# A transformer block on one core: products put next to their own kind, and the constants of the feed-forward part made weight by weight

## What was changed

Three things are done. In every block, `Mix` of the sequence before moves from the end of the block before to the start of the block, directly ahead of `S1` and `Turn4`; `Shift` goes directly behind `Turn2` (into other columns of `bank_mix`, with waits that keep the readers and writers of this bank apart). `XVal`, `XTurn`, `Up` and `Down` are placed anew around them; the number of these steps stays. In group 0 the constants are made for one weight at a time: the scale rows of the first weight are transposed in a step of their own, the rows of u are turned in the third block by transposes out of `x1_norm`, the absolute values of the second weight come later, and the ternary weights of the first weight (`Ternary`, 0) move into group 1. The order of the tail is rewritten in the same manner. Blocks 2 and 3, the insertions of group 0 and group 1, and the functions (removed lines of lists and of `scales` stand in the kernel above; blocks 0 and 1 are rearranged in the same way):

```diff
...
     block2 = [
+        (-1, "Keep", 0), (-2, "Store", 1),
+        (0, "Mix", 0, 0), (0, "Mix", 0, 1), (0, "Evict", 0), (0, "S1", 2), (0, "Turn4", 0), (0, "ResBias", 1),
+        (-1, "Turn3", 1), (-1, "NtHigh", 1),
+        (0, "Max", 2, 0), (-1, "NtLow", 1), (0, "Norm4", 0),
         (1, "XProj", 2), (1, "Bias", 2),
+        (-1, "LowRank"), (-1, "LowHigh"), (0, "Max", 2, 1), (-1, "LowLow"),
+        (1, "XProj", 3), (1, "Bias", 3),
+        (0, "Turn2", 0), (0, "Shift", 2), (0, "MaxRow", 2), (0, "ShiftLoad", 2),
+        (0, "AttnHigh", 0), (0, "AttnLow", 0),
+        (0, "S2", 1), (0, "Exp", 1, 0), (0, "Exp", 1, 1), (1, "StackQ", 0), (1, "StackK", 0),
+        (-1, "Up", 0), (-1, "Relu", 0), (-1, "Square", 0),
+        (0, "Out", 0), (0, "OutSum", 0), (2, "XNorm"), (-1, "SqLow", 0),
         (-1, "Up", 1), (-1, "Relu", 1), (-1, "Square", 1),
     ]
     block3 = [
+        (0, "Mix", 1, 0), (0, "Mix", 1, 1), (0, "Evict", 1), (0, "S1", 3), (0, "Turn4", 1),
         (0, "Max", 3, 0), (0, "Norm4", 1),
+        (-1, "Up", 2), (-1, "Relu", 2), (-1, "Square", 2), (0, "Max", 3, 1), (-1, "SqLow", 1),
+        (-1, "Up", 3), (-1, "Relu", 3), (-1, "Square", 3), (-1, "SqLow", 2),
+        (-1, "Up", 4), (-1, "Relu", 4), (-1, "Square", 4),
+        (0, "Turn2", 1), (0, "Shift", 3), (0, "MaxRow", 3), (0, "ShiftLoad", 3),
+        (0, "AttnHigh", 1), (0, "AttnLow", 1), (-1, "SqLow", 3),
         (0, "S2", 2), (0, "Exp", 2, 0), (0, "Exp", 2, 1),
+        (1, "XVal", 0), (1, "ValSum", 0),
+        (0, "Out", 1), (0, "OutSum", 1), (0, "Stats2", 0), (0, "Rstd2", 0), (1, "Load", 0),
+        (-1, "Up", 5), (-1, "Relu", 5), (-1, "Square", 5),
+        (1, "XVal", 1), (1, "ValSum", 1), (0, "Norm2", 0),
     ]
...
+        block1 = [step for step in block1 if step[1] not in ("XTurn", "XTHigh", "XTLow", "XLoad")]
+        at = block1.index((0, "ValSum", 3))
+        block1[at:at] = [(0, "XVal", 3)]
+        at = block1.index((0, "Shift", 1))
         block1[at:at] = [(0, "Sums", 0)]
+        block1 += [(0, "RowScale")]
+        at = block2.index((0, "S1", 2))
+        block2[at:at] = [(0, "Absolute", 1), (0, "ChunkSums", 1)]
+        at = block2.index((1, "StackQ", 0))
+        block2[at:at] = [(0, "Signs", 0)]
         at = block2.index((0, "AttnLow", 0)) + 1
         block2[at:at] = [(0, "OverHalf", 0)]
+        at = block2.index((1, "XProj", 2))
+        block2[at:at] = [(0, "Sums", 1)]
+        at = block2.index((0, "AttnLow", 0))
+        block2[at:at] = [(0, "Scales", 0)]
+        at = block2.index((0, "Signs", 0))
+        block2[at:at] = [(0, "Sums", 2), (0, "RowsHigh")]
+        block2 += [(0, "OverHalf", 1), (0, "RowsLow"), (0, "Signs", 1)]
+        at = block3.index((0, "Turn2", 1))
+        block3[at:at] = [(0, "Sums", 3)]
         at = block3.index((0, "AttnLow", 1)) + 1
+        block3[at:at] = [(0, "Scales", 1), (0, "LowWeights")]
     if before == 1:
         at = block0.index((-1, "AttnLow", 2)) + 1
         block0[at:at] = [(-1, "OverHalf", 2)]
         at = block0.index((-1, "OutSum", 2)) + 1
         block0[at:at] = [(-1, "OverHalf", 3)]
+        at = block0.index((0, "ResBias", 0)) + 1
+        block0[at:at] = [(-1, "Ternary", 0)]
         block0 += [(-1, "Ternary", 1)]
...
+                if step == 1:
+                    pe.wait_ge(row_scaled, 2)
+                    for u in range(HC):
+                        pe.transpose(bank_f[:, u // 4, (u % 4) * P:(u % 4 + 1) * P], scale_row[:, u * P:(u + 1) * P], ident[:, :])
+                    pe.wait_ge(low_loaded, 16 * LOW_LOADS)
+                    for c in range(DC):
+                        mm = pe.matmul(bank_f[:, 0, FV_COL + c * RANK:FV_COL + (c + 1) * RANK], v_in[:, c * P:(c + 1) * P],
+                                       fb_in[:, :], start=True, stop=True)
+                    mm.then_inc(sums_made, 1)
+                    return
                 if step == 2:
                     pe.wait_ge(u_scaled, 2)
                     for u in range(HC):
-                        mm = pe.matmul(bank_f[:, u // 4, (u % 4) * P:(u % 4 + 1) * P],
-                                       pj_part[:, u // 2, (u % 2) * P:(u % 2 + 1) * P], ident[:, :], start=True, stop=True)
+                        mm = pe.transpose(bank_f[:, u // 4, (u % 4) * P:(u % 4 + 1) * P], u_copies[:, u * P:(u + 1) * P], ident[:, :])
                     mm.then_inc(sums_made, 1)
                     return
                 pe.wait_ge(parts_added, 5)
-                pe.wait_ge(row_scaled, 2)
-                pe.matmul(bank_f[:, 0, 0:D], ones[:, :], pj_part[:, 0, :], start=True, stop=True)
-                for u in range(HC):
-                    pe.matmul(bank_f[:, 0, D + u:D + u + 1], scale_row[:, u * P:(u + 1) * P], ident[:, 0:1], start=True, stop=True)
-                pe.wait_ge(low_loaded, 16 * LOW_LOADS)
-                for c in range(DC):
-                    mm = pe.matmul(bank_f[:, 0, FV_COL + c * RANK:FV_COL + (c + 1) * RANK], v_in[:, c * P:(c + 1) * P],
-                                   fb_in[:, :], start=True, stop=True)
-                mm.then_inc(sums_made, 1)
+                pe.wait_ge(low_made, 1)
+                pe.matmul(bank_f[:, 0, 0:D], ones[:, :], pj_part[:, 0, :], start=True, stop=True).then_inc(sums_made, 1)
...
-                    pe.wait_ge(xt_lo_made, 2 * g + 1)
+                    pe.wait_ge(vals_made, SG * g)
...
             def shift(g, b):
                 pe.wait_ge(max_taken, 2 * (SG * g + b + 1))
-                need(pe, x1_made, SG * g + b - 1)
-                pe.transpose(bank_mix[:, 0:P], maxima[:, b, :], ident[:, :]).then_inc(max_turned, 1)
+                if b == 1 and first_group(g):
+                    pe.wait_ge(max_rows_made, 1)
+                pe.transpose(bank_mix[:, D:D + P], maxima[:, b, :], ident[:, :]).then_inc(max_turned, 1)
...
                     pe.wait_ge(vals_made, n + 1)
-                    if b == SG - 1 and last_group(g):
-                        pe.wait_ge(x1_made, n)
-                    else:
-                        pe.wait_ge(max_rows_made, n + 2)
+                    need(pe, x1_made, n)
...
             def out_proj(g, b):
                 pe.wait_ge(at_lo_made, SG * g + b + 1)
+                if b < 2 or not last_group(g):
+                    pe.wait_ge(max_rows_made, SG * g + b + 3)
...
-                act.activation(max_rows[:, cols], bank_mix[0:HEADS, 0:P], ACT.Copy).then_inc(max_rows_made, 1)
+                act.activation(max_rows[:, cols], bank_mix[0:HEADS, D:D + P], ACT.Copy).then_inc(max_rows_made, 1)
...
             def attn_high(g, b):
                 act.wait_ge(attn_turned, SG * g + b + 1)
+                if b < 2 or not last_group(g):
+                    act.wait_ge(max_turned, SG * g + b + 3)
...
+            def scales(g, step):
+                if step == 0:
+                    dve.wait_ge(sums_made, 2)
+                    dve.tensor_copy(fc_scale[:, :].rearrange("p (a n) -> p a n", a=2), bank_f[:, :, 0:512:P])
...
+                    dve.tensor_tensor(u_copies.rearrange("p (h a r) -> p h a r", h=HC, r=RANK),
+                                      u_cols[:, :, :].unsqueeze(2).to_broadcast([P, HC, P // RANK, RANK]),
+                                      fc_inverse[:, :].unsqueeze(2).unsqueeze(3).to_broadcast([P, HC, P // RANK, RANK]),
+                                      ALU.mult).then_inc(u_scaled, 1)
...
+                    return
+                dve.wait_ge(sums_made, 4)
+                dve.tensor_scalar(pj_scale[:, :], bank_f[:, 0, 0:D], 1.0 / HID, SCALE_MIN, ALU.mult, ALU.max
+                                  ).then_inc(sums_read, 1)
+                dve.wait_ge(sums_read, 2)
                 dve.tensor_scalar(pj_half[:, :], pj_scale[:, :], 0.5, None, ALU.mult).then_inc(row_scaled, 1)
```

More of the change, by code:

```diff
@@ L66, in period @@
         (-2, "Keep", 1),
[L67 to L80, removed]
+        (-1, "Mix", 2, 0), (-1, "Mix", 2, 1), (-1, "Evict", 2), (0, "S1", 0), (-1, "Turn4", 2),
+        (0, "Max", 0, 0), (-1, "Norm4", 2), (-2, "SqLow", 4),
+        (0, "XVal", 2), (0, "ValSum", 2), (0, "Max", 0, 1),
@@ new lines, in period @@
+        (-2, "Up", 6), (-2, "Relu", 6), (-2, "Square", 6),
+        (-2, "Up", 7), (-2, "Relu", 7), (-2, "Square", 7), (-2, "SqLow", 5),
+        (-1, "Turn3", 0), (1, "XTurn", 0), (-1, "NtHigh", 0),
+        (-1, "Turn2", 2), (0, "Shift", 0), (0, "MaxRow", 0), (0, "ShiftLoad", 0),
+        (-1, "AttnHigh", 2), (-2, "SqLow", 6), (-1, "AttnLow", 2), (1, "XTHigh", 0), (-2, "SqLow", 7), (-1, "NtLow", 0),
+        (-1, "S2", 3), (-1, "Exp", 3, 0), (-1, "Exp", 3, 1), (0, "ResBias", 0),
+        (-2, "Down", 0), (-2, "Gain", 0), (-2, "Sum", 0), (1, "XTLow", 0),
@@ L81, in period @@
+        (-1, "Out", 2), (-1, "OutSum", 2),
         (-2, "Down", 1), (-2, "Gain", 1), (-2, "Sum", 1),
-        (0, "StackQ", 1), (0, "StackK", 1), (-2, "Store", 0), (2, "XLoad"),
+        (0, "XVal", 3),
+        (0, "StackQ", 1), (0, "StackK", 1), (-2, "Store", 0),
     ]
     block1 = [
```

(123 more changed lines are left out.)

## What the kernel has to compute

```python
x = x + tanh(g_xattn) * attention(value=ctx, key=ctx, query=layernorm(x), mask)   # 16 heads of depth 16
# feed-forward, 256 -> 1024 -> 256
def bitlinear(x, w):
    scale = clip(mean(abs(w), axis=1), 1e-5)
    return x @ (clip(round(w / scale), -1, 1) * scale).T
n = layernorm(x)
h = bitlinear(n, w_fc) + gate * (n @ v.T @ fast_b.T @ u.T)                        # rank 16
x = x + tanh(g_ffn) * bitlinear(relu(h) ** 2, w_proj)
```

## The kernel as it stood

| what | before |
|---|---|
| time, median of 3 runs | 470.59 us (468.71 to 470.74) |
| time of the profiled execution | 470.53 us |
| its span | 468.7 us |
| PE busy | 427.0 us (91%) |
| DVE, ACT, POOL busy | 292.4, 252.2, 189.9 us |
| PE busy in 0-25, 25-50, 50-75 us | 10.85, 21.17, 22.84 of 25 us |
| granted clock in 0-25, 25-50, 50-75 us | 0.88, 0.84, 0.73 |
| PE busy in 200-250, 250-300, 300-350 us | 49.61, 49.61, 49.57 of 50 us, clock 1.00 |
| PE busy in 400-435, 435-469 us | 31.14 of 35, 27.39 of 34 us |
| PE waits of Shift for DVE (L690 on L1082) | 4.5 us in 9 waits |

### Its profile

How to read it: one execution, slowest core, us unless ns; L and a number is a source line. 1 busy time by engine, 2 the same in 40 slices (tenths; PEclk the granted TensorE clock), 3 DMA queues, 4 the chain that set the end, 5 groups by cost and what they waited for, 6 DMA issues and landing times.

```text
span 468.7 us, 13099 instructions
## 1 busy us (share of the span) xinstructions
PE 427.0 (91%) x4950; PEld 354.6 (76%) x4950; DVE 292.4 (62%) x620; ACT 252.2 (54%) x408; POOL 189.9 (41%) x208
## 2 busy tenths in 40 slices
PE   2588897879999999999999999999999999798986
PEld 2386686657888778987788788878897778677885
DVE  7554669626865677556964695568755564555544
ACT  3235532536854676457735675467645771477724
POOL 6113911513624353525425353334351443235544
PEclk9859777989999999999999999999999999999999
DMA  6681111141103410151115110331112101300010
GB/s 198 167 276 42 52 24 25 25 130 32 50 13 103 111 32 25 40 169 36 36 27 160 42 45 14 101 110 27 24 44 79 37 31 37 84 2 2 24 40 29
DMA packets 31386, 29.85 MB, mean 64 GB/s; under 512 B 6108, under 2 KB 28756, under 8 KB 31340
## 3 DMA queue, kind: packets, MB, share of 16 engines
q1 hardware_dynamic: 31084, 28.70, 21.9%
q10 hardware_dynamic: 256, 0.52, 0.4%
HBM read 16.34 MB, written 4.21 MB: 44 GB/s over the span
## 4 chain that ended last, share of the span: by engine, by line
PE 73%; issue 10%; DVE 6%; ACT 6%; POOL 2%; DMA 1%; ACTq 0%; SPq 0%; POOLq 0%; DVEq 0%
PE bank_f L783 12%; PE bank_x L654 8%; PE bank_mix L719 7%; PE bank_score L683 7%; PE bank_score L703 6%; PE bank_f L810 5%; PE bank_f L811 5%; PE bank_mix L591 5%; PE bank_x L591 3%; PE bank_mix L726 3%; PE bank_f L786 3%; ACT relu L931 2%; PE bank_f L591 2%; PE bank_mix L732 1%; DMA c_in<-in_ctx_t 1%
## 5 line engine op out<-in xcount | busy, mean ns | idle before, releaser
L1060 DVE TENSOR_REDUCE maxima<-bank_score 128x8 f32<-128x1024 f32 x64 | 78.0, 1220 | 50.6 <-PE bank_score L683 50.6
L1189 POOL TENSOR_TENSOR square<-relu 128x512 f32<-128x512 f32 (+1 forms) x72 | 74.9, 1043 | 83.5 <-ACT relu L931 80.8
L889 ACT ACTIVATE probs<-bank_score 128x1024 f32<-128x1024 f32 x64 | 62.0, 1020 | 17.9 <-PE bank_score L703 17.9
L931 ACT ACTIVATE relu<-bank_f,fc_scale 128x512 f32<-128x512 f32 (+1 forms) x72 | 45.5, 632 | 31.7 <-PE bank_f L786 31.7
L1117 DVE TENSOR_TENSOR sq_lo<-square,sq_hi 128x512 fp32r<-128x512 f32 (+1 forms) x72 | 46.0, 651 | 22.6 <-POOL square L1189 22.5
L1195 POOL TENSOR_TENSOR kept<-y,kept 128x256 f32<-128x256 f32 x32 | 23.7, 740 | 88.6 <-DVE y L1123 88.5
L810 PE MATMUL bank_f<-pj_tern,sq_hi 128*128 128x256 f32 x200 | 50.5, 291 | 0.0
L811 PE MATMUL bank_f<-pj_tern,sq_lo 128*128 128x256 f32 x200 | 48.5, 281 | 0.0
L683 PE MATMUL bank_score<-k_stack,q_stack 17*128 17x128 f32 x1024 | 40.1, 295 | 9.0 <-DMA q_stack<-qk 5.7
L683 PEld LDWEIGHTS bank_score<-k_stack,q_stack 17*128 17x128 f32 x1024 | 33.8, 196 | 17.0 <-issue 9.1
L783 PE MATMUL bank_f<-nt_hi,fc_tern 128*128 128x512 f32 (+1 forms) x144 | 46.4, 403 | 0.0
(11 more groups left out here) (160 smaller groups left out, 872.6 us busy)
## 6 DMA issues: line engine op xcount, KB each, us to landing
x_in<-in_x SPq DMA_DIRECT2D x8, 512.0 KB, 3.9
c_in<-in_ctx_t SPq DMA_DIRECT2D x8, 512.0 KB, 4.7
res<-in_x SPq DMA_DIRECT2D x16, 256.0 KB, 2.8
out_x<-kept SPq DMA_DIRECT2D x16, 256.0 KB, 2.3
q_stack<-qk SPq DMA_DIRECT2D x112, 32.0 KB, 2.0
k_stack<-qk SPq DMA_DIRECT2D x112, 32.0 KB
q_stack<-max_rows SPq DMA_DIRECT2D x128, 2.0 KB
fc_in<-in_w_fc_t SPq DMA_DIRECT2D x1, 1024.0 KB, 5.4
```

The costliest lines, as they stand in the source:

```text
L889: act.activation(probs[:, 8 * t:8 * (t + 1), :].rearrange("p h t -> p (h t)"), bank_score[:, 2 * t:2 * t + 2, :].rearrange("p r n -> p (r ...
L931: act.activation(relu[:, u % 2, cols], bank_f[:, u % 2, 0:cols.stop - cols.start], ACT.Relu, scale=fc_scale[:, u:u + 1]).then_inc(relu_mad ...
L1060: dve.tensor_reduce(maxima[:, b, 0:HEADS].rearrange("p (j r) -> p r j", r=QUARTERS)[:, 2 * t:2 * t + 2, :], bank_score[:, 2 * t:2 * t + 2, ...
L1189: pool.tensor_tensor(square[:, u % 2, cols], relu[:, u % 2, cols], relu[:, u % 2, cols], ALU.mult).then_inc(square_made, 1)
```

## On the chip

Slower: a run takes 3.6% more time than it did.

The changed kernel takes 486.54 us (median of 4 runs, 483.04 to 490.1) against 469.92 us before (median of 4, 468.71 to 470.74): ratio 1.0356, 95% interval 1.0276 to 1.0436. It is slower by 16.6 us. One of the four executions of the first experiment (468.1 us) ran in a slower state of the chip and is left out of its ratio.

A forecast was written before the change was run, and what follows sets the result against it. TensorE was taken to bound the kernel, so only shorter product streams or fewer stalls in the first and last groups could help. 5 + 2.5 + 2 + 1.5 = 11 us gave 459.5 us, range 451 to 467 us.

The forecast's parts named there:

- the first groups: From 75 to 100 us PE's queue is thin; moving Mix, Shift and the ternary weights gives chains more room: 2 us.
- the switches of kind: Mix directly ahead of S1 saves one way out and one way in for each of 32 sequences: 5 us counted, 7 at most.
- the waits of Shift: Shift behind Turn2 saves a smaller switch and most of its 4.5 us wait, some returning for both maxima: 2.5 us.
- The bound: TensorE bounds the kernel: in the middle groups it is busy 49.6 of 50 us at the full clock.
- u's rows: Turning u's rows by transposes halves the 16 instructions, which took 3.8 us: 1.5 us.
- the tail: The end of the kernel, which the prediction left unchanged and gave no gain.
- The rival that was named: AttnHigh waits for Shift, Shift for both maxima: 0.5 us in 32 blocks, 16 us, ending at 481; slower: chance 0.09.

The follow-up runs named there:

- the first experiment: The changed kernel with XStats and XRstd of group g+2 alone moved from the second block to the third, behind AttnLow of sequence 0: 459.66 us, ratio to before 0.9794.

## Afterwards

### Why the prediction was wrong

- **The measured outcome.** The forecast was 459.5 us, faster by 11 us; measured were 486.54 us against 469.92 us. The main cause is one step of VectorE's queue that the forecast did not price: `XStats`, the first reading of `x_in` of the group after next, was moved ahead of the residual sum of sequence 3, while the load of `x_in` kept its place behind 16 stack loads in SyncE's queue. In five groups VectorE stood 4.2 to 5.5 us at this step (24.1 us with the first load of the kernel), the residual sum came late, Mix waited 17.7 us for it, and in the 8.3 us behind each long stall the granted clock of TensorE was 0.50 to 0.62. With `XStats` put behind `AttnLow` in the third block, and all else of the change kept, the kernel took 459.66 us; with the load issued from ScalarE's queue instead, 458.02 us; with `XStats` put early in the kernel before, alone, that kernel took 519.14 us.

- **The step that failed.** The prediction said that moving Mix, Shift and the ternary weights "gives the chains more room" in the first groups, and elsewhere it priced only the switches of kind and the waits of Shift; a new stall of TensorE behind VectorE in the middle groups stood at nothing in its sum, and its rival priced one only at Shift, for the maxima. It went through what PE's order gains and did not go through VectorE's queue step by step, where the change had put a wait for a DMA ahead of work that PE needs. The move of `XStats` is named neither in the prediction nor in the description of the change. The trace of the kernel before had what was needed: VectorE wrote the residual sum of sequence 3 at 197.15 us, `x_in` was issued only at 201.08 us and read at 211.08 us. A reader put ahead of that sum, some 14 us earlier, stands there before its load is even issued.

- **The bound.** That PE bounds the middle groups, at 49.6 of 50 us busy, was right, and it means that a new stall is paid in full, and again in clock: 14.8 us of waits and 12.4 us of longer busy time for the same 4934 products make up 27.2 of the 27.8 us between the spans of the changed kernel and of the one with `XStats` put later.

- **The sum of the gains (11 us forecast).** With `XStats` put later, the rest of the change gained 9.5 us (459.66 against 469.16 us for the kernel before, measured beside it), nearly the forecast sum. That it comes so near is partly luck, for its parts came out otherwise, as the next points show; none of them was run by itself.

- **The switches of kind (5 us forecast).** The rows bear the mechanism out. With `XStats` put later, it is 1.01 us from the start of Mix to that of S1 (204.18 to 205.19 us), just what it was from Mix to its successor before (212.69 to 213.70 us), and 0.33 us from the single product ahead of Mix to Mix (203.85 to 204.18 us), as from the one ahead of S1 before. One way out (0.12 us) and one way in (0.10 us) are thus gone in each sequence, and passing from one kind of strips to the other costs nothing that shows: by these distances an estimate of 7 us in 32 sequences, the upper figure that the prediction named.

- **Shift (2.5 us forecast).** Its waits for VectorE went from 4.5 to 1.4 us. In the middle groups 16 sequences take 196.46 us instead of 202.14 us, 0.36 us less for each; the switches are 0.22 us of it by the estimate above, and how much of the rest is Shift's stays open.

- **The first groups and u's rows (2 and 1.5 us forecast), the tail (nothing).** With `XStats` put later, S1 of the ninth sequence starts 8.0 us earlier than before; eight sequences at 0.36 us would give 2.9 us of it, so some 5 us are left for the first groups (an estimate). The products that turn u's rows went from 3.8 us (16 of 431 ns) to 1.1 us (8 of 279 ns) of busy time, at a granted clock of 0.50 before and 1.00 after; whether the end moved by it was not run. The prediction counted nothing for the tail, whose order the change rewrites; the last two groups with the tail got longer, from S1 of the 25th sequence to the end 141.7 us instead of 140.1 us.

- **The rival that was named** (Turn2 followed at once by Shift, which needs both maxima, and AttnHigh waiting for Shift: 481 us) gave nearly the measured time by another mechanism: Shift waited 1.4 us for the maxima in the whole run. A time that fits does not show its cause; the waits do.

### What to carry to other kernels

When a list of steps is reordered, check for each engine's queue every step that waits for a DMA: what stands behind it, and when that load is issued by its own queue, not when its buffer comes free. A reader that has been fed with slack can be moved forward only by that slack; otherwise the load has to move too, for instance to a queue with nothing long ahead of it. On an engine that is busy all the time a stall has to be priced with the slower clock behind it: here 14.8 us of waits came with another 12.4 us.

### What the runs showed of the hardware

- Issuing a DMA takes time of the queue that issues it, and what stands behind waits: the 16 stack loads of 32 KB of half a group took 5.14 us (8) and 5.74 us (8) of SyncE's queue, 0.64 and 0.72 us each, so the load of `x_in` behind them went out 6.95 us after the start of the last transposes that read the old one. From ScalarE's queue it went out 0.9 us after them.
- Behind a stall of 3.89 us, TensorE, until then at work at 1.00, ran at a granted clock of 0.50 from 206.6 to 214.6 us and was back at 1.00 by 216.6 us; in the first 8.3 us behind four other stalls of 2.6 to 4.5 us the mean was 0.59 to 0.62. At 0.50, Mix took 1.93 us instead of 1.08 us and S1 2.09 instead of 1.17 us.
- Two kinds of strip products, of columns (Mix) and of rows (S1), followed each other without a gap of their own (1.01 us from start to start), while the pair of fp32r products ahead of Mix in the kernel before took 0.56 us and the pair behind it 0.58 us, instead of 0.46 us.
